# Layer 1 of an interaction tower: weights held still, products moving, the result transposed back

## Chip, core and metric

One core of one Trainium2 chip. The metric is the time of one execution in microseconds (us), the median of several runs.

## What is computed

For 1024 samples, 39 table rows of 16 numbers are looked up; two interaction layers follow, and a small network on top. Cut to what matters:

```python
e = jnp.stack([tbl_0[ids[:, 0]], tbl_1[ids[:, 1]], ...], axis=1)   # 1024 x 39 x 16
X0 = Xi = e
for W in (W0, W1):                       # W0: 39*39 x 128, W1: 39*128 x 128
    z = jnp.einsum('bmd,bnd->bdmn', X0, Xi).reshape(B, 16, -1)
    Xi = jnp.einsum('bdp,po->bod', z, W)
    res.append(Xi)
z = jnp.sum(jnp.concatenate(res, axis=1), axis=-1)                 # 1024 x 256
h = jnp.maximum(jnp.concatenate([z, dense_ctx], axis=1) @ W_top1 + b_top1, 0.0)
h = jnp.maximum(h @ W_top2 + b_top2, 0.0)
y = h @ W_top3
```

All numbers are float32.

## The kernel before

The batch is cut into 8 tiles of 128 samples, a tile into 4 chunks ("quarters", q) of 32 samples, that is 512 columns (sample and d). Chunks are counted through, c = 4t + q. Each engine runs its own program over all chunks; semaphores tie them.

Layer 1 needs, for each column, the products of all pairs of fields. By symmetry seven steps (s = 0 to 6) are enough: in each, VectorE multiplies a block of 117 rows (78 in step 0) by the same rows shifted by s fields (`product`, L402), into a ring of 7 buffers `z_sb`. So product (c, s) waits for step (c, s-7) on TensorE. The blocks `a_sb` and `b_sb` are brought by DMAs on SP's queue (L281 to L302). TensorE multiplies each product by its weights (`weigh`, L628): the 512 columns of `z_sb` are the stationary side, in 4 groups of 128, and the weights `w0_sb` move, 128 columns. The seven steps add up in one bank, `acc[c % 2]`, with columns of the chunk on the partitions, the 128 outputs on the free side, group by group.

After step 6 of a chunk ScalarE copies the bank to `x1g_sb` (`keep_x1g`, L530). TensorE meanwhile runs step 0 of the next chunk, into the other bank, and then multiplies the copy by the tile's fields laid out in blocks (`pair_sums`, L655, 32-row groups; the blocks `xd_sb` come from `turn_x` on TensorE, L641, and `diagonal` on VectorE, L421). ScalarE evicts the four result banks (`keep_g`, L537). From them layer 2's part is summed a tile later in 39 matmuls (`sum_x2`, L668), spread over steps in the table `SUM_AT`, and the network follows: `hidden_1`, `add_context` on VectorE (L431), a relu on ScalarE (`keep_h1`), `hidden_2`, `output`, at the steps named in `H1_AT`, `ADD_AT`, `H2_AT` and `Y_AT`.

The next tile is prepared in between. GpSimd gathers its rows of the large tables (L330). Small tables are looked up by matmuls with a one-hot matrix (`pick_next`, at `PICK_AT`) and a selection on VectorE (`small_select`, at `SELECT_AT`); `repeat` copies the rows, TensorE turns them (`turn_s`, at `TURN_AT`), ScalarE keeps the turned rows (`keep_s`), and SP's loads of the next tile begin. In these tables (q, s) means: after step s of quarter q, in each engine's own program. `context` (L771), at the start, multiplies the 17 context rows by all 1024 samples, 512 at a time.

Of the kernel before, what the change touches and what calls it, by code (L numbers as in the profile page):

```python
# [33 lines left out]
FIELDS, DIM, BATCH, OUT = 39, 16, 1024, 128  # L34
TILE = 128
TILES = BATCH // TILE
CHUNKS = 4
COLS = TILE * DIM // CHUNKS
TURNS = (13, 0, 26)
SHIFTS = list(range(7))  # L40
STEPS = len(SHIFTS)
# [5 lines left out]
GROUPS = 4  # L47
# [8 lines left out]

HOT = 9

SUM_AT = {(1, 5): 4, (1, 6): 4, (2, 1): 4, (2, 2): 4, (2, 5): 4, (2, 6): 4,
          (3, 1): 4, (3, 2): 4, (3, 3): 4, (3, 4): 3}  # L60
H1_AT = [(3, 6), (0, 1)]
ADD_AT = (1, 2)
H2_AT = [(0, 4), (0, 5)]
# [4 lines left out]
LAST_H2_AT = [(3, 4), (3, 5)]  # L68
LAST_Y_AT = (3, 6)

PICK_AT = [(1, 2), (1, 3), (1, 4)]
HOT_AT = (0, 3)
SELECT_AT = [(2, 0), (2, 1), (2, 2)]
REPEAT_AT = (2, 3)
TURN_AT = [(2, 3), (2, 4)]
DIAGONAL_AT = 1
B_GROUPS = [1, 2, 4]
WARM_AFTER = 12

# [11 lines left out]
def build(nc, ctx_t, ids, small_ids, hot_ids, tables, w0_mn, w0_nm, w1, wt1, wt1_rest, wt2, bt2, wt3,  # L91
# [10 lines left out]
    with ExitStack() as ctx:  # L102
        def sbuf(name, shape, dt=f32):
            return ctx.enter_context(nc.sbuf_tensor(name, shape, dt))

        def sem(name):
            return ctx.enter_context(nc.semaphore(name))


        w0_sb = sbuf("w0_sb", [STACK, STEPS, OUT])  # L110
# [5 lines left out]
        ident_sb = sbuf("ident_sb", [128, 128])  # L116
# [17 lines left out]
        a_sb = sbuf("a_sb", [STACK, 2, COLS])  # L134
        z_sb = sbuf("z_sb", [STACK, Z_RING, COLS])

        x1g_sb = sbuf("x1g_sb", [128, 2, GROUPS, OUT])
        xd_sb = sbuf("xd_sb", [128, 2, GROUPS, PAIR, EXT])

# [27 lines left out]
        acc = [ctx.enter_context(nc.psum_tensor(f"acc{k}", [128, COLS], f32)) for k in range(2)]  # L167
# [37 lines left out]
        b_in = [[sem(f"b_in_{side}_{k}") for k in range(len(B_GROUPS))] for side in ("even", "odd")]  # L205
        z_ready = sem("z_ready")
        w0_done = sem("w0_done")
        x1g_ready = sem("x1g_ready")
        xg_turned = sem("xg_turned")
        xd_ready = sem("xd_ready")  # L210
# [13 lines left out]
        def wait(engine, semaphore, value):  # L224

            if value > 0:
                engine.wait_ge(semaphore, value)
# [9 lines left out]
        def banks_before(t):  # L237

            return banks + HOT_BANKS * (t - 1) if t else 0
# [95 lines left out]
        def _(dve):  # L335
# [66 lines left out]
            def product(t, q, s):  # L402

                c = CHUNKS * t + q
                rows, slot = ROWS[s], s % Z_RING

                chunks = c // 2 + 1
                if s == 0:
                    dve.wait_ge(a_in[q % 2], 16 * len(TURNS) * chunks)
                elif s in B_GROUPS:  # L410
                    n = B_GROUPS.index(s)
                    dve.wait_ge(b_in[q % 2][n], 16 * b_group_size(n) * chunks)
                wait(dve, w0_done, STEPS * c + s - Z_RING + 1)
                if SHIFTS[s]:
                    shifted = b_sb[:, q % 2, s - 1, :]
                else:
                    shifted = s_sb[0:rows, t % 2, PART * q:PART * (q + 1), :].rearrange("r b d -> r (b d)")
                nc.vector.tensor_tensor(z_sb[0:rows, slot, :], shifted, a_sb[0:rows, q % 2, :],  # L418
                                        ALU.mult).then_inc(z_ready, 1)
# [18 lines left out]
            def chunk(t, q):  # L438

                c = CHUNKS * t + q  # L440
                for s in range(STEPS):
                    product(t, q, s)
                    if s == DIAGONAL_AT and c:
                        diagonal(c - 1)
                    if (q, s) == ADD_AT and t >= 2:
                        add_context(t - 2)
                    if t + 1 < TILES:
                        if (q, s) == HOT_AT:
                            small_hot(t + 1)
                        if (q, s) in SELECT_AT:  # L450
                            k = SELECT_AT.index((q, s))
                            small_select(t + 1, k, wide[k])
                        if (q, s) == REPEAT_AT:
                            repeat(t + 1)
# [32 lines left out]
        def _(act):  # L487
# [31 lines left out]
            def keep_s(t, n):  # L519

                act.wait_ge(s_turned, 4 * t + n + 1)
                if n == 0:
# [4 lines left out]
                nc.scalar.copy(s_sb[:, t % 2, :, DS * n:DS * (n + 1)],  # L527
                               wide[n][0:HEIGHT, :].rearrange("r (d b) -> r b d", d=DS)).then_inc(s_ready, 1)

            def keep_x1g(c):  # L530

                act.wait_ge(w0_done, STEPS * (c + 1))
                wait(act, g_done, c - 1)
                nc.scalar.copy(x1g_sb[:, c % 2, :, :], acc[c % 2][:, :].rearrange("p (g n) -> p g n", g=GROUPS)  # L534
                               ).then_inc(x1g_ready, 1)
# [16 lines left out]
            def keep_h2(t):  # L552
                act.wait_ge(top_done, 4 * t + 3)
                for k in range(H2 // 128):
                    nc.scalar.activation(h2_sb[:, k, :], top_ps[:, k * TILE:(k + 1) * TILE], ACT.Relu,
                                         bias=bt2_sb[:, k:k + 1]).then_inc(top_ready, 1)
# [5 lines left out]
            def chunk(t, q):  # L562
                c = CHUNKS * t + q
                if c:
                    keep_x1g(c - 1)
                    keep_g(c - 1)
                if q == 0 and t >= 2:
                    keep_h1(t - 2)
                    keep_h2(t - 2)
                if q == 1 and t >= 2:  # L570
                    keep_y(t - 2)
                if q == 2 and t + 1 < TILES:
                    for n in range(4):
                        keep_s(t + 1, n)
                if q == 3 and t + 2 < TILES:
                    far(t + 2)
                if t >= 1 and q == (2 if t == TILES - 1 else 3):
                    keep_z2(t - 1)
# [11 lines left out]

            keep_h1(TILES - 2)
            keep_h2(TILES - 2)
            keep_x1g(CHUNKS * TILES - 1)
            keep_y(TILES - 2)
            act.wait_ge(g_done, CHUNKS * TILES)
# [15 lines left out]
        def _(pe):  # L611
# [16 lines left out]
            def weigh(c, s):  # L628

                pe.wait_ge(z_ready, STEPS * c + s + 1)  # L630
                if s == 0:
                    wait(pe, x1g_ready, c - 1)
                rows, slot = ROWS[s], s % Z_RING
                for g in range(GROUPS):
                    last = nc.tensor.matmul(acc[c % 2][:, g * OUT:(g + 1) * OUT],  # L635
                                            z_sb[0:rows, slot, g * 128:(g + 1) * 128], w0_sb[0:rows, s, :],
                                            start=(s == 0 and g == 0),
                                            stop=(s == STEPS - 1 and g == GROUPS - 1))
                last.then_inc(w0_done, 1)

            def turn_x(t, q):  # L641

# [8 lines left out]
            def pair_sums(c):  # L651

                t, q = divmod(c, CHUNKS)
                pe.wait_ge(x1g_ready, c + 1)
                pe.wait_ge(xd_ready, c + 1)  # L655
                wait(pe, g_ready, PARTS * c)
                if q == 1 and t + 1 < TILES:
                    pe.wait_ge(block_masked, banks_before(t + 2))
                if q == 2 and t + 1 < TILES:
                    pe.wait_ge(s_ready, 4 * (t + 2))  # L660
                for g in range(GROUPS):
                    for r in range(PARTS):
                        part = slice(32 * r, 32 * (r + 1))
                        last = nc.tensor.matmul(wide[r][:, g * PAIR * EXT:(g + 1) * PAIR * EXT],  # L664
                                                x1g_sb[part, c % 2, g, :],
                                                xd_sb[part, c % 2, g, :, :].rearrange("p j m -> p (j m)"),
                                                start=True, stop=True)
                last.then_inc(g_done, 1)  # L668
# [45 lines left out]
            def last_layers(t, q, s):  # L714
# [3 lines left out]
                if t >= 1:  # L718
                    sums = LAST_SUM_AT if last else SUM_AT
                    if at in sums:  # L720
# [36 lines left out]
            def chunk(t, q):  # L757
                c = CHUNKS * t + q
                for s in range(STEPS):
                    weigh(c, s)  # L760
                    if s == 0:
                        if c:
                            pair_sums(c - 1)
                        turn_x(t, q)
                    if t + 1 < TILES:
                        if (q, s) in PICK_AT:
                            pick_next(t + 1, PICK_AT.index((q, s)))
                        if (q, s) in TURN_AT:
                            turn_s(t + 1, TURN_AT.index((q, s)))
                    last_layers(t, q, s)  # L770
# [27 lines left out]
                chunk(t, q)  # L798

            t, u = TILES - 1, (TILES - 1) % 2  # L800
            pair_sums(CHUNKS * TILES - 1)
            sum_x2(t, 0, FIELDS)

# [10 lines left out]
            for k in range(H1 // 128):  # L814
                last = last_hidden_1(1, z2_sb[:, :], k)
                if k % 2:
                    last.then_inc(last_h1_done, 1)
            for half in range(2):
                pe.wait_ge(last_h1_ready, half + 1)
                for k in range(H2 // 128):  # L820
                    for n in (2 * half, 2 * half + 1):
                        last = nc.tensor.matmul(wide[k][:, 0:TILE], wt2_sb[:, n, k * 128:(k + 1) * 128], h1_sb[:, n, :],
                                                start=(n == 0), stop=(n == H1 // 128 - 1))
# [3 lines left out]
            for n in range(H2 // 128):  # L827
                last = nc.tensor.matmul(wide[2][0:1, 0:TILE], wt3_sb[:, n:n + 1], h2_sb[:, n, :],
                                        start=(n == 0), stop=(n == H2 // 128 - 1))
# [54 lines left out]
```

## Time and profile before

| | |
|---|---|
| median of 3 runs | 459.46 us (459.16 to 459.65) |
| profiled execution, time | 460.26 us |
| its span | 458.0 us |
| busy: TensorE, matmuls | 417.6 us (91%) |
| busy: TensorE, weight loads | 396.9 us (87%) |
| busy: GpSimd, VectorE, ScalarE | 245.3, 233.6, 140.5 us (54%, 51%, 31%) |
| mean granted TensorE clock | 0.962 |

A clock of 1.00 is 2.4 GHz, 0.50 is 1.2 GHz. PE is TensorE's matmul side and PEld its weight loads, which overlap matmuls; DVE is VectorE, ACT ScalarE, POOL GpSimd, SP SyncE. A float32 matmul is two instructions in the trace, and a float32 transpose is one. Durations of single matmuls overlap, so what one costs is read from the distance between starts.

### The profile page before, as it was taken

The numbers are of one execution on the slowest core, as the hardware profiler recorded it, in microseconds if no ns is written. First come the engines' busy times: TensorE is split into PE (matmuls) and PEld (weight loads), VectorE is DVE, ScalarE is ACT, GpSimd is POOL, SyncE is SP. The second block draws the span as 40 slices with busy tenths as digits, with TensorE's granted clock in tenths as the row PEclk, the third lists the DMA queues.
The fourth block names the chain that finished last, engine by engine and source line by source line (L and its number), as shares of the span: only waits on it lengthen the run. The fifth ranks groups of instructions, "written<-read, shape, count | busy, mean of one in ns | idle before, by whom it ended". The sixth has DMA issues, their size and how long they took to land.

```text
span 458.0 us, 9995 instructions
## 1 busy us (share of the span) xinstructions
PE 417.6 (91%) x4162; PEld 396.9 (87%) x4162; DVE 233.6 (51%) x407; ACT 140.5 (31%) x254; POOL 245.3 (54%) x235
## 2 busy tenths in 40 slices
PE   0295699889999999999999999999999999999987
PEld 0253599779999899999999999989999999999976
DVE  0292559266835394546645483539354764443210
ACT  1223023422342322332433334232333142322321
POOL 5777777877777777777777787776000000000000
PEclk9986599959999999999999999999999999999999
DMA  6521779988447632775066714763264406640000
GB/s 182 140 63 46 212 226 260 283 249 241 133 124 223 209 113 61 227 218 161 15 199 206 226 30 141 219 199 111 72 230 150 141 14 218 211 148 1 1 1 2
DMA packets 46031, 67.59 MB, mean 148 GB/s; under 512 B 9284, under 2 KB 17216, under 8 KB 45859
## 3 DMA queue, kind: packets, MB, share of 16 engines
q1 hardware_dynamic: 37349, 64.16, 44.1%
q0 software_dynamic: 7392, 1.91, 4.0%
q10 hardware_dynamic: 1246, 0.90, 0.7%
q8 instruction: 33, 0.54, 0.5%
q14 instruction: 11, 0.09, 0.1%
HBM read 13.25 MB, written 0.00 MB: 29 GB/s over the span
## 4 chain that ended last, share of the span: by engine, by line
PE 80%; SPq 12%; DMA 3%; DVE 2%; issue 2%; ACT 1%; DVEq 0%
PE acc L635 38%; PE top_ps L679 13%; PE wide L664 7%; SPq L300 5%; PE wide L745 4%; PE wide L616 3%; PE top_ps L701 3%; PE xg_ps L646 2%; PE acc L776 2%; SPq L307 2%; SPq L296 2%; DMA rest_tables<-in_tbl 2%; PE xg_ps L679 2%; SPq L269 2%; PE top_ps L692 1%
## 5 line engine op out<-in xcount | busy, mean ns | idle before, releaser
L330 POOL DMA_INDIRECT rows_sb<-in_tbl,ids_sb x231 | 245.1, 1061 | 73.5 <-issue 70.1
L635 PE MATMUL acc<-w_sb,z_sb 117*128 117x128 f32 (+1 forms) x1792 | 238.9, 282 | 12.9 <-DVE z_sb L418 12.9
L635 PEld LDWEIGHTS acc<-w_sb,z_sb 117*128 117x128 f32 (+1 forms) x1792 | 220.6, 196 | 16.3 <-issue 10.8
L418 DVE TENSOR_TENSOR z_sb<-b_sb,a_sb 117x512 f32<-117x512 f32 x192 | 129.2, 689 | 106.8 <-PE acc L635 94.6
L541 ACT COPY g_sb<-wide 128x320 f32<-128x320 f32 x124 | 74.4, 753 | 68.3 <-PE wide L664 68.3
L679 PE MATMUL top_ps<-g_sb,w_sb 128*128 128x128 f32 x546 | 72.2, 275 | 0.0
L679 PEld LDWEIGHTS top_ps<-g_sb,w_sb 128*128 128x128 f32 x546 | 66.5, 192 | 0.0
L534 ACT COPY x1g_sb<-acc 128x512 f32<-128x512 f32 x32 | 18.8, 587 | 105.2 <-PE acc L635 105.2
L418 DVE TENSOR_TENSOR z_sb<-s_sb,a_sb 78x512 f32<-78x512 f32 x32 | 22.1, 692 | 36.3 <-DMA a_sb<-s_sb 26.3
L664 PE MATMUL wide<-xd_sb,x1g_sb 32*128 32x80 f32 x1024 | 37.1, 282 | 0.9 <-DVE block_sb L370 0.7
L664 PEld LDWEIGHTS wide<-xd_sb,x1g_sb 32*128 32x128 f32 x1024 | 32.3, 190 | 5.0 <-issue 1.1
L376 DVE TENSOR_REDUCE rows_sb<-block_sb 128x48 f32<-128x480 f32 x27 | 26.2, 971 | 0.9
L527 ACT COPY s_sb<-wide 124x512 f32<-124x512 f32 x30 | 16.2, 589 | 25.6 <-PE wide L616 25.6
L745 PE MATMUL wide<-hot_tables,early_hot 125*128 125x161 f32 (+1 forms) x18 | 4.8, 459 | 19.8 <-DMA rest_tables<-in_tbl 19.8
L745 PEld LDWEIGHTS wide<-hot_tables,early_hot 125*128 125x128 f32 (+1 forms) x18 | 4.6, 323 | 19.8 <-issue 19.8
L745 PE MATMUL wide<-hot_tables,hot_sb 125*128 125x161 f32 (+1 forms) x126 | 20.8, 300 | 0.0
L360 DVE TENSOR_TENSOR row_sb<-small_ids_f,wide 128x3 f32<-128x3 f32 x25 | 3.8, 152 | 32.8 <-PE wide L745 32.8
L616 PE MATMUL wide<-ident_sb,rows_sb 128*124 128x128 f32 x128 | 18.3, 291 | 0.0
L616 PEld LDWEIGHTS wide<-ident_sb,rows_sb 128*124 128x124 f32 x128 | 16.7, 190 | 1.5 <-issue 1.5
L745 PEld LDWEIGHTS wide<-hot_tables,hot_sb 125*128 125x128 f32 (+1 forms) x126 | 17.9, 190 | 0.0
L701 PE MATMUL top_ps<-h_sb,wt_sb 128*128 128x128 f32 x112 | 15.4, 280 | 2.0 <-ACT h_sb L550 2.0
L370 DVE TENSOR_TENSOR block_sb<-wide,row_hot_sb 128x480 f32<-128x480 f32 x25 | 16.4, 657 | 1.0 <-issue 0.2
(71 smaller groups left out, 211.8 us busy)
## 6 DMA issues: line engine op xcount, KB each, us to landing
b_sb<-s_sb SPq DMA_DIRECT2D x192, 234.0 KB
a_sb<-s_sb SPq DMA_DIRECT2D x93, 78.0 KB
hot_ids_sb<-in_hot_ids SPq DMA_DIRECT2D x7, 576.0 KB
rows_sb<-in_tbl,ids_sb POOLq DMA_INDIRECT x231, 3.9
small_ids_sb<-in_small_ids SPq DMA_DIRECT2D x1, 1152.0 KB, 8.8
wt_sb<-in_wt SPq DMA_DIRECT2D x2, 512.0 KB
w_sb<-in_w_mn SPq DMA_DIRECT2D x1, 351.0 KB
w_other<-in_w_nm SPq DMA_DIRECT2D x1, 351.0 KB
```

What stands on the lines that cost most here:

```text
L300: sp.dma_start(b_sb[:, q % 2, k - 1, :], s_sb[SHIFTS[k]:SHIFTS[k] + STACK, t % 2, columns, :].rearrange("r b d -> r (b d)")).then_inc(b_in ...
L330: nc.gpsimd.indirect_dma_start(rows_sb[:, u, f * DIM:(f + 1) * DIM], None, tables[f], bass.IndirectOffsetOnAxis(ap=ids_sb[:, t, f:f + 1], ...
L376: nc.vector.tensor_reduce(rows_sb[:, t % 2, fields.start * DIM:fields.stop * DIM].rearrange("p (f d) -> p f d", d=DIM), block_sb[:, :, :, ...
L418: nc.vector.tensor_tensor(z_sb[0:rows, slot, :], shifted, a_sb[0:rows, q % 2, :], ALU.mult).then_inc(z_ready, 1)
L534: nc.scalar.copy(x1g_sb[:, c % 2, :, :], acc[c % 2][:, :].rearrange("p (g n) -> p g n", g=GROUPS)).then_inc(x1g_ready, 1)
L541: nc.scalar.copy(kept_samples(c)[:, r], summed(r)).then_inc(g_ready, 1)
L616: last = nc.tensor.transpose(wide[n][0:HEIGHT, k * TILE:(k + 1) * TILE], rows[:, DS * n + k, :], ident_sb[:, :])
L635: last = nc.tensor.matmul(acc[c % 2][:, g * OUT:(g + 1) * OUT], z_sb[0:rows, slot, g * 128:(g + 1) * 128], w0_sb[0:rows, s, :], start=(s = ...
L664: last = nc.tensor.matmul(wide[r][:, g * PAIR * EXT:(g + 1) * PAIR * EXT], x1g_sb[part, c % 2, g, :], xd_sb[part, c % 2, g, :, :].rearrang ...
L679: last = nc.tensor.matmul(bank[:, 0:TILE], w1_sb[:, m, :], g_sb[:, t % 2, m, :], start=(m == 0), stop=(m == FIELDS - 1))
L701: last = nc.tensor.matmul(top_ps[:, k * TILE:(k + 1) * TILE], wt2_sb[:, n, k * 128:(k + 1) * 128], h1_sb[:, n, :], start=(n == 0), stop=(n ...
L745: last = nc.tensor.matmul(bank[:, j * WIDTH:(j + 1) * WIDTH], hot[0:lines[f], f * TILE:(f + 1) * TILE], small_table(f), start=True, stop=True)
```

## The change

Layer 1 changes sides. `w0_sb` of a step becomes the stationary side, and the product's 512 columns move, in one matmul a step. The bank then holds the outputs on the partitions and the columns on the free side. What follows needs it the other way, so a new copy on ScalarE (`keep_x1t`) brings it to `x1t_sb`, four new transposes on TensorE (`turn_x1`) write it back, turned, into the same bank, and `keep_x1g` copies it as before, after a new semaphore `x1_turned`. The transposes stand after step 0 of the next chunk. `pair_sums` and `turn_x` move from after step 0 to after step 1; picks, selections, `repeat` and turns each move one step later, `diagonal` from after product 1 to after product 2. The 39 sums are spread over 8 places instead of 10, the first one step later. After the last chunk the transposes stand ahead of the last `pair_sums`.

```diff
-SUM_AT = {(1, 5): 4, (1, 6): 4, (2, 1): 4, (2, 2): 4, (2, 5): 4, (2, 6): 4,
-          (3, 1): 4, (3, 2): 4, (3, 3): 4, (3, 4): 3}
+SUM_AT = {(1, 6): 5, (2, 2): 5, (2, 3): 5, (2, 6): 5, (3, 0): 4, (3, 2): 5, (3, 3): 5, (3, 4): 5}
-PICK_AT = [(1, 2), (1, 3), (1, 4)]
+PICK_AT = [(1, 3), (1, 4), (1, 5)]
-SELECT_AT = [(2, 0), (2, 1), (2, 2)]
-REPEAT_AT = (2, 3)
-TURN_AT = [(2, 3), (2, 4)]
-DIAGONAL_AT = 1
+SELECT_AT = [(2, 1), (2, 2), (2, 3)]
+REPEAT_AT = (2, 4)
+TURN_AT = [(2, 4), (2, 5)]
+DIAGONAL_AT = 2
...
+        x1t_sb = sbuf("x1t_sb", [OUT, COLS])
...
+            def keep_x1t(c):
+
+                act.wait_ge(w0_done, STEPS * (c + 1))
+                wait(act, x1_turned, c)
+                nc.scalar.copy(x1t_sb[:, :], acc[c % 2][:, :]).then_inc(x1t_ready, 1)
+
             def keep_x1g(c):
 
-                act.wait_ge(w0_done, STEPS * (c + 1))
+                act.wait_ge(x1_turned, c + 1)
                 wait(act, g_done, c - 1)
...
                 if c:
+                    keep_x1t(c - 1)
                     keep_x1g(c - 1)
                     keep_g(c - 1)
...
+            keep_x1t(CHUNKS * TILES - 1)
             keep_x1g(CHUNKS * TILES - 1)
...
                 rows, slot = ROWS[s], s % Z_RING
+                nc.tensor.matmul(acc[c % 2][:, :], w0_sb[0:rows, s, :], z_sb[0:rows, slot, :],
+                                 start=(s == 0), stop=(s == STEPS - 1)).then_inc(w0_done, 1)
+
+            def turn_x1(c):
+
+                pe.wait_ge(x1t_ready, c + 1)
                 for g in range(GROUPS):
-                    last = nc.tensor.matmul(acc[c % 2][:, g * OUT:(g + 1) * OUT],
-                                            z_sb[0:rows, slot, g * 128:(g + 1) * 128], w0_sb[0:rows, s, :],
-                                            start=(s == 0 and g == 0),
-                                            stop=(s == STEPS - 1 and g == GROUPS - 1))
-                last.then_inc(w0_done, 1)
+                    last = nc.tensor.transpose(acc[c % 2][:, g * OUT:(g + 1) * OUT],
+                                               x1t_sb[:, g * 128:(g + 1) * 128], ident_sb[:, :])
+                last.then_inc(x1_turned, 1)
...
                     weigh(c, s)
-                    if s == 0:
+                    if s == 0 and c:
+                        turn_x1(c - 1)
+                    if s == 1:
                         if c:
                             pair_sums(c - 1)
                         turn_x(t, q)
...
             t, u = TILES - 1, (TILES - 1) % 2
+            turn_x1(CHUNKS * TILES - 1)
             pair_sums(CHUNKS * TILES - 1)
```

## Rows read from the trace of the kernel before

**Rows 1.** The page: busy time (share, instructions), and granted clock in 40 slices.

```profile
PE 417.6 (91%) x4162; PEld 396.9 (87%) x4162; DVE 233.6 (51%) x407; ACT 140.5 (31%) x254; POOL 245.3 (54%) x235
...
PEclk9986599959999999999999999999999999999999
```

**Rows 2.** The page: the chain that ended last, shares of the span.

```profile
PE 80%; SPq 12%; DMA 3%; DVE 2%; issue 2%; ACT 1%; DVEq 0%
```

**Rows 3.** Stretch 206.20:255.56: length, busy PE PEld DVE ACT POOL, clock, DMA share, GB/s.

```profile
206.20:255.56 49.36, 49.03 (x517) 47.45 (x517) 27.90 (x48) 16.74 (x31) 38.39 (x37) 1.00 0.51 153
```

**Rows 4.** Waits: engine, line, releaser: us in total, times, longest.

```profile
DVE z_sb L418 <- PE acc L635: 104.6, 103, 1.8
...
PE acc L635 <- DVE z_sb L418: 12.9, 2, 9.1
```

**Rows 5.** Timeline, 200 to 240 us: start, us, engine, line, instructions; weight loads.

```profile
220.78 0.97 PEld L635 LDWEIGHTS acc<-w_sb,z_sb 117*128 117x128 f32 x8
...
223.46 0.96 PEld L616 LDWEIGHTS wide<-ident_sb,rows_sb 128*124 128x124 f32 x8
...
224.34 0.97 PEld L635 LDWEIGHTS acc<-w_sb,z_sb 117*128 117x128 f32 x8
```

**Rows 6.** Timeline of weight loads, the context products at the start.

```profile
27.62 0.18 PEld L776 LDWEIGHTS acc<-ctx_sb,wt_ctx 17*128 17x128 f32 x1 [0.24 <-issue]
28.05 0.18 PEld L776 LDWEIGHTS acc<-ctx_sb,wt_ctx 17*128 17x128 f32 x1 [0.24 <-issue]
```

**Rows 7.** Tile acc: the same products, duration in ns, least, median and most.

```profile
L776 PE MATMUL acc<-ctx_sb,wt_ctx x16: 587/784/1056, 27.1 to 36.5; 17*128 17x512 f32 x16
```

**Rows 8.** Timeline, 200 to 240 us: other widths.

```profile
205.75 0.33 PEld L646 LDWEIGHTS xg_ps<-ident_sb,s_sb 39*128 39x128 f32 x4
...
208.63 0.85 PEld L745 LDWEIGHTS wide<-hot_tables,hot_sb 125*128 125x128 f32 x6
...
209.43 1.00 PEld L635 LDWEIGHTS acc<-w_sb,z_sb 117*128 117x128 f32 x8
```

**Rows 9.** Groups by line and form: busy us, mean ns of one, idle before.

```profile
L646 PEld LDWEIGHTS xg_ps<-ident_sb,s_sb 39*128 39x128 f32 x128 | 10.7, 143 | 2.8 <-issue 0.2
```

**Rows 10.** Timeline, 200 to 240 us: from quarter 0 to quarter 1 of a tile.

```profile
202.81 1.95 PE L635 MATMUL acc<-w_sb,z_sb 117*128 117x128 f32 x16
...
203.91 0.59 ACT L534 COPY x1g_sb<-acc 128x512 f32<-128x512 f32 x1 [0.26 <-PE acc L635]
...
204.69 0.98 PEld L664 LDWEIGHTS wide<-xd_sb,x1g_sb 32*128 32x128 f32 x32
```

**Rows 11.** Timeline, 191 to 203 us: the chain ahead of hidden_2.

```profile
196.75 2.76 PEld L635 LDWEIGHTS acc<-w_sb,z_sb 117*128 117x128 f32 x24
...
198.02 0.69 DVE L418 TENSOR_TENSOR z_sb<-b_sb,a_sb 117x512 f32<-117x512 f32 x1 [0.70 <-PE acc L635]
...
200.03 0.97 PEld L701 LDWEIGHTS top_ps<-h_sb,wt_sb 128*128 128x128 f32 x8 [0.52 <-ACT h_sb L550]
```

**Rows 12.** Timeline, 200 to 240 us: a diagonal and the VectorE operation behind it.

```profile
212.48 0.48 DVE L427 TENSOR_TENSOR xd_sb<-xg_ps,consts_sb 128x312 f32<-128x312 f32 x1
212.87 0.15 DVE L360 TENSOR_TENSOR row_sb<-small_ids_f,wide 128x3 f32<-128x3 f32 x1
```

**Rows 13.** Timeline, 84 to 122 us: the first step of tile 1.

```profile
92.76 0.69 DVE L418 TENSOR_TENSOR z_sb<-s_sb,a_sb 78x512 f32<-78x512 f32 x1 [10.04 <-DMA a_sb<-s_sb]
...
93.50 2.07 PE L635 MATMUL acc<-w_sb,z_sb 78*128 78x128 f32 x8 [3.76 <-DVE z_sb L418]
```

**Rows 14.** Stretches, as rows 3: the clock at the context products and before tile 1.

```profile
27.00:29.00 2.00, 2.00 (x7) 0.78 (x6) 1.90 (x5) 0.59 (x1) 1.39 (x3) 1.00 0.06 9
...
92.50:93.00 0.50, 0.00 (x0) 0.00 (x0) 0.24 (x1) 0.00 (x0) 0.43 (x1) 0.50 0.88 225
```

**Rows 15.** Timeline, 424 to 458 us: after the last step of layer 1.

```profile
438.00 0.59 ACT L534 COPY x1g_sb<-acc 128x512 f32<-128x512 f32 x1 [0.27 <-PE acc L635]
...
438.64 0.98 PEld L664 LDWEIGHTS wide<-xd_sb,x1g_sb 32*128 32x128 f32 x32 [0.44 <-ACT x1g_sb L534]
```

More of the change, by code:

```diff
@@ L207, in build @@
         w0_done = sem("w0_done")
+        x1t_ready = sem("x1t_ready")
+        x1_turned = sem("x1_turned")
         x1g_ready = sem("x1g_ready")
```

## The prediction

> **What bounds the kernel now.** I read the page first: TensorE's matmul side is busy for 91% of the span, and its granted clock is at the upper of its two levels (2.4 GHz) in all slices but a few early ones [rows 1]. The chain that ended last is TensorE for 80% [rows 2]. Busy matmul time is no proof, since ends are modelled, so next came one whole tile (128 samples, four chunks): from 206.20 to 255.56 us the clock is 1.00 and TensorE idles 0.33 of 49.36 us [rows 3]. The waits say the same from the other side: VectorE's products wait for TensorE 103 times, 104.6 us in all, but TensorE waits for a product only twice, 12.9 us [rows 4], and both times lie before 94 us. So from tile 1 on the time is the sum of TensorE's issue intervals. DMA, GpSimd, ScalarE and VectorE matter only where one of them makes TensorE wait.
>
> What is an issue interval? In an undisturbed stretch the starts at 220.78 and 223.46 us are 24 instructions apart (a step of layer 1, 8 instructions; a portion of sums, 8; another step, 8): 2.68/24 = 0.1117 us each, 0.893 us a step [rows 5]. A float32 product is two instructions here, so 4 groups make 8. The 0.97 us over eight loads is seven intervals and one load of 0.19; loads overlap products and are no cost in themselves.
>
> **The step itself.** It becomes one product with 512 moving columns, 2 instructions. The trace has this form in the context products, at the full clock: loads at 27.62 and 28.05 us, so 0.43 us an instruction, 0.86 a step [rows 6, 7, 14]. They have 17 rows and not 117. Two more widths test whether columns set the interval. Six picks with 161 columns take 0.80 us (208.63 to 209.43), 0.133 each, against 0.112 with 128; four transposes with 39 columns start about 0.06 apart, (0.33 - 0.14)/3 with 0.14 for one load [rows 8, 9]. From 128 to 161 and to 512 columns that is 0.65 and 0.83 ns a column: the loads are hidden already, and holding w0 stationary saves almost nothing. Four times the columns cost 3.85 times the interval. Saving: 0.893 - 0.86 = 0.033 us a step. Bounds from the reading of 0.43 (0.42 to 0.44): 0.053 to 0.013.
>
> **The transposes.** Each chunk gets four. Eight transposes of the rows take 0.88 us (223.46 to 224.34) [rows 5], one instruction each, so 0.44 us for four, all on TensorE's path. Tiles 1 to 7 have 28 chunks, 196 steps. Transposes: +28 x 0.44 = +12.3. Steps: -196 x 0.033 = -6.5, bounds -10.4 and -2.5.
>
> A rule that speaks against this change: the Trainium skill, "TensorE: Matmul & The Clock Gate", Part 4: PE-mode transpose, says that the clock's upper level doesn't engage for transposes. The row of 0.11 us a transpose, in a tile at a clock of 1.00, speaks against it; by the rule 0.44 would be 0.88, and the time that of rival (c).
>
> **First wait: TensorE for x1t_ready.** Behind it on TensorE stand step 1 and all that follows. ScalarE's copy of a bank takes 0.59 us and is covered by step 0 of the next chunk. After the last steps of quarters 1, 2 and 3 sums or hidden-layer work stand between, some 0.9 us, so it is free. After quarter 0 nothing does. There steps 6 and 0 start their products at 202.81, the copy starts at 203.91 and ends at 204.50 [rows 10]. With steps of 0.86 the place for the next product is at 202.81 + 1.72 = 204.53; the signal comes at 204.55, a load takes an interval of 0.11, so the transposes start at 204.66: 0.13 late, seven times, +0.9. Bounds 0 (the copy starts earlier) and 0.21 each (a load of 0.19).
>
> **Second wait: ScalarE for x1_turned,** with x1g, the four evictions of the sums and hidden-layer work queued behind it. The last transpose ends 0.61 us after the first starts (three intervals and a product's latency of 0.275, which is 1.95 less 15 intervals [rows 10]); the copy takes 0.59, hand-overs 0.09: 1.29. TensorE has in the meantime 0.44 of transposes and 0.86 of step 1, 1.30, and the sums begin about 0.09 later than their place anyway (204.69, against 202.81 + 16 x 0.1117 = 204.60 [rows 10]). Cost 0, cover 0.1 us; if it is gone, each 0.1 us costs 2.8 us over 28 chunks.
>
> **What moves by a step.** Sums, picks, selections, turns and evictions move together, so their distances stay. SP's loads for the next tile follow a signal one step later, 0.9 us; the products run up to seven steps ahead of TensorE, which waited for none after 94 us [rows 4], so 0. GpSimd's gathers wait for the same turn, with two buffers: 0. Layer 2 has 39 sums a tile either way.
>
> One distance doesn't stay. The diagonal goes from behind product 1 to behind product 2. In quarter 1 add_context follows product 2 and now stands behind the diagonal, and TensorE waits for this chain: steps 2 to 4 of quarter 0 start loading at 196.75, the next load has its place at 196.75 + 3 x 0.893 = 199.43, but hidden_2 starts at 200.03: 0.60 us lost. Product 2 starts at 198.02, released by step 2; product, add_context, relu and hand-overs take 2.01 us [rows 11]. The diagonal takes 0.48 alone, 0.39 with another operation behind it [rows 12]. New start: 196.75 + 3.28 + 0.39 - 0.03 (step 2 now ends 0.43 + 0.59 [rows 7] after its first product starts, before 0.78 + 0.275) = 196.75 + 3.64, against a place at + 2.58: 1.06 lost, 0.46 more. Tiles 2 to 7 have it: +2.8. Bounds 0 (the diagonal hidden after all) and 3.5 (0.48 and more hand-overs).
>
> **Start and end.** Tile 0 is free: TensorE waits 3.76 us for tile 1's first product, and VectorE there for a DMA [rows 13]; the extra 0.2 us a chunk goes in. The clock is 0.50 from 92.5 us until the ninth slice of the page ends, 103 us [rows 1, 14], so the first transposes of tile 1 cost twice: +0.4. At the end nothing covers the copies: between the start of the copy at 438.00 and the sums at 438.64 [rows 15] come a second copy, 0.59, the transposes, 0.61, and hand-overs, 0.09: +1.3.
>
> **Sum.** 12.3 - 6.5 + 0.9 + 2.8 + 0.4 + 1.3 = +11.2 us. On the profiled execution, 460.26 us (span 458.0), that is 471.5; the median of the runs is 0.8 below it, so 470.7.
>
> **Rivals.**
> (a) The clock doesn't fall at 92.5 us, as TensorE ends tile 0 later and idles less. The stretch to 103 has 9.6 us at half speed, so up to 4.8 us come back, less what the b loads hold up: 466 to 468. For: the clock fell only 1 us before the idle ended. Against: the idle shrinks by well under 1 us.
> (b) Both new waits are exposed in each chunk, by a load that can't be drawn ahead of a wait or a late copy: 0.2 us x 28 = 5.6 to twice that, 476 to 482. For: cover of 0.1 us. Against: three of four first waits have 0.9 us to spare.
> (c) Transposes run at half speed, 0.44 x 28 = 12.3 more: 483. Against: 0.88 for eight [rows 5]. The skill's rule above belongs here.
> (d) Not slower: the weight loads, not the columns, set the interval. By the slope from 39 to 128 columns, (112 - 60)/89 = 0.58 ns, 512 columns take 0.33 us, a step 0.67, and 196 x 0.223 = 43.7 come back against 17.7 for all else: 433.5. It decides where a step saves 17.7/196 = 0.09, from 0.40 us an instruction down. Against: 0.43 in the context products [rows 6], and 161 columns [rows 8].
> The skill, same page, section "Back-to-back issue gap", speaks for (d): 81 ns for 128 columns and 131 for 512 in a stream of loads and products. An estimate by that page's ratio, a step of 0.36 us, is 373 us; the trace's ratio is 3.85, so the rule gets a small part of (d)'s chance.
> (e) The clock falls during the wide products: it did so while the context products ran, in the third and fourth slice [rows 1]. Held through seven tiles it would double some 345 us, about 815. Against: those use 17 of 128 rows, and other work stands between here.
>
> **How the numbers follow.** Forecast 71%, (a) 9%, (b) 10%, (c) 3%, (d) 5%, (e) 2%. The range takes the step's bounds (-3.9, +4.0), those of the waits, (a), and the near part of (b): 464 to 478. A measurement can tell about 0.2%, 0.9 us. Faster is (d), 5%; the same, a chance meeting of low bounds, 2%; slower 93%.
>
> **What would show it.** Layer 1: 448 matmul instructions instead of 1792, 0.43 us apart, and 128 new transposes, 0.11 apart. Copies of layer 1's banks double to 64. The wait before hidden_2 grows from 0.60 to about 1.06 us, with the diagonal between product 2 and add_context. A whole tile takes some 50.8 us instead of 49.36. From the first copy after the last step 1.9 us pass to the sums instead of 0.64. Wrong would be a step under 0.80 us, TensorE idling at each chunk's first wait, or a clock under 1.00 after 103 us.

## The result, and the profile after

The changed kernel takes 467.39 us, median of 4 runs (463.9 to 470.05), against 459.33 us (459.16 to 459.65, 4 runs): a ratio of 1.017, interval 1.0096 to 1.0245. Its executions lie further apart than those of before, so it ran again beside 20 runs of before (e8 below): 468.45 us against 459.43, 1.0201, interval 1.018 to 1.0222. That is +9.0 us: slower, as both intervals lie above 1, by about 2%, and inside the range. 470.7 us was forecast, 3.3 us above the first median and 2.2 above the second. The profiled execution takes 465.94 us (span 464.1), one of the shorter ones, 5.7 us above that of before.

The page of the kernel after, busy time, granted clock and chain, beside [rows 1] and [rows 2]:

```profile
PE 421.4 (91%) x2946; PEld 281.2 (61%) x2946; DVE 233.4 (50%) x407; ACT 158.7 (34%) x286; POOL 258.1 (56%) x235
...
PEclk9976599899999999999999999999999999999999
...
PE 69%; POOL 19%; issue 6%; DMA 2%; DVE 2%; ACT 2%; DVEq 0%
```

Weight loads fall from 396.9 to 281.2 us and TensorE has 1216 instructions fewer, yet its matmul side is as busy as before. The loads were hidden, so their going frees nothing. ScalarE has 18 us more: the copies that double. The ninth slice, at half clock before, is at full clock now. The chain goes through GpSimd's gathers early on; the end of this section comes to that.

The tile `acc`, kernel after: products and transposes (count, ns least/median/most, first and last start, forms), and ScalarE's new copy.

```profile
L644 PE MATMUL acc<-z_sb,w_sb x448: 589/592/1221, 48.6 to 442.2; 117*128 117x512 f32 x128, 78*128 78x512 f32 x22
L651 PE MATMUL acc<-ident_sb,x1t_sb x128: 270/273/330, 60.2 to 443.9; 128*128 128x128 f32 x128
L536 ACT COPY x1t_sb<-acc x32: 585/585/587, 59.5 to 442.8; 128x512 f32<-128x512 f32 x32
```

The counts are those forecast. What decides is one whole tile, and the start. Stretches of the kernel after (length, busy PE PEld DVE ACT POOL, clock, DMA share, GB/s), the first from one hidden_2 to the next, as [rows 3] has a whole tile of before:

```profile
199.91:250.39 50.48, 49.70 (x364) 33.69 (x364) 27.91 (x49) 19.04 (x34) 39.51 (x37) 1.00 0.51 155
...
81.00:82.00 1.00, 1.00 (x6) 1.00 (x6) 1.00 (x3) 0.12 (x1) 0.69 (x2) 0.50 1.06 280
...
85.00:86.00 1.00, 1.00 (x6) 0.52 (x5) 0.87 (x2) 0.96 (x2) 1.00 (x1) 1.00 1.00 353
...
93.00:94.00 1.00, 1.00 (x3) 0.38 (x3) 0.21 (x1) 0.00 (x0) 0.69 (x2) 1.00 0.73 234
```

A tile takes 50.48 us instead of 49.36, at full clock. TensorE idles 0.78 us of it instead of 0.33.

The timeline of the kernel after, 195 to 240 us: the chain ahead of hidden_2, as [rows 11]; the step from quarter 0 to quarter 1, as [rows 10]; and four transposes that wait for nothing.

```profile
196.38 2.74 PE L644 MATMUL acc<-z_sb,w_sb 117*128 117x512 f32 x6
...
197.51 0.69 DVE L420 TENSOR_TENSOR z_sb<-b_sb,a_sb 117x512 f32<-117x512 f32 x1 [2.69 <-PE acc L644]
...
198.12 0.48 DVE L429 TENSOR_TENSOR xd_sb<-xg_ps,consts_sb 128x312 f32<-128x312 f32 x1
...
198.51 0.68 DVE L437 TENSOR_TENSOR h_sum<-top_ps,ctx_h 128x512 f32<-128x512 f32 x1
...
199.23 0.63 ACT L558 ACTIVATE h_sb<-h_sum 128x512 f32<-128x512 f32 x1 [1.69 <-DVE h_sum L437]
...
199.91 1.16 PE L715 MATMUL top_ps<-h_sb,wt_sb 128*128 128x128 f32 x8 [0.79 <-ACT h_sb L558]
...
200.90 1.02 PE L644 MATMUL acc<-z_sb,w_sb 117*128 117x512 f32 x2
...
202.66 1.89 PE L644 MATMUL acc<-z_sb,w_sb 117*128 117x512 f32 x4
...
203.72 0.58 ACT L536 COPY x1t_sb<-acc 128x512 f32<-128x512 f32 x1 [0.23 <-PE acc L644]
...
204.35 0.42 PEld L651 LDWEIGHTS acc<-ident_sb,x1t_sb 128*128 128x128 f32 x4 [0.64 <-ACT x1t_sb L536]
204.38 0.63 PE L651 MATMUL acc<-ident_sb,x1t_sb 128*128 128x128 f32 x4
...
204.85 1.02 PE L644 MATMUL acc<-z_sb,w_sb 117*128 117x512 f32 x2
...
205.80 0.98 PEld L678 LDWEIGHTS wide<-xd_sb,x1g_sb 32*128 32x128 f32 x32 [0.76 <-ACT x1g_sb L542]
...
216.62 0.60 PE L651 MATMUL acc<-ident_sb,x1t_sb 128*128 128x128 f32 x4
...
217.06 1.02 PE L644 MATMUL acc<-z_sb,w_sb 117*128 117x512 f32 x2
```

Six products take 2.74 us: less the last one's 0.59, five intervals of 0.43, so 0.86 us a step as forecast. The transposes take 217.06 - 216.62 = 0.44 us. The diagonal stands between product 2 and add_context and costs 0.39 us there. After six intervals hidden_2 had its place at 196.38 + 2.58 = 198.96. The step behind it starts at 200.90, and eight intervals of 0.1117 before that is 200.01: 1.05 us are lost, where [rows 11] lost 0.60. (The first product behind the wait is recorded at 199.91, together with its load and 0.1 us ahead of that, so the shown idle of 0.79 is too small.) At the quarter's step the transposes should begin at 202.66 + 4 x 0.43 = 204.38 and the next product at 204.82; it starts at 204.85. The first wait costs 0.03 us, not 0.13. The copy behind the transposes costs nothing: the sums' place is at 204.85 + 0.86 = 205.71, they begin 0.09 later, as in [rows 10].

The end, and the start. Timeline of the kernel after, 430 to 464 us and 37 to 84 us:

```profile
442.83 0.58 ACT L536 COPY x1t_sb<-acc 128x512 f32<-128x512 f32 x1 [0.23 <-PE acc L644]
...
444.80 0.98 PEld L678 LDWEIGHTS wide<-xd_sb,x1g_sb 32*128 32x128 f32 x32 [0.91 <-ACT x1g_sb L542]
...
79.57 0.98 DVE L399 COPY rows_sb<-rows_sb 128x1248 f32<-128x1248 f32 x1 [5.46 <-DMA rows_sb<-in_tbl,ids_sb]
...
80.73 1.97 PE L626 MATMUL wide<-ident_sb,rows_sb 128*124 128x128 f32 x8 [3.80 <-DVE rows_sb L401]
```

At the end 1.97 us lie between the first copy and the sums, where [rows 15] had 0.64: +1.33, as forecast. The start went another way. The gathers of tile 1's rows landed late in this execution, VectorE waited 5.46 us for them, and TensorE idled 3.80 us inside tile 0, not ahead of tile 1 as in [rows 13]. The clock read 0.50 at 81 us, right after that idle, and was back at 1.00 by 85 us, while [rows 1] and [rows 14] have it low from 92.5 to 103. Tile 1 then starts at full clock.

In tile 1 the gathers hold TensorE once more. The kernel after, the chain that ended last in order of time (start, us, what), and below it a line of the waits (us in total, times, longest):

```profile
115.57 6.63 DMA rows_sb<-in_tbl,ids_sb
123.29 1.14 PE wide L626 x8
...
PE wide L626 <- DVE rows_sb L401: 4.4, 2, 3.8
```

At 123.29 us TensorE turns tile 2's rows, after a second wait of 0.59 us for them, and up to there the chain runs through GpSimd's gathers. So until 123 us the gathers and not TensorE set the time of this execution, and the three groups of transposes that the change puts into tile 1 before that point (3 x 0.44 = 1.3 us) add nothing to it. In the profile of before these rows are copied by 120.2 us, and TensorE, which had run at half clock, turns them at 124.85 without a wait.

The marks of hidden_2 lie at 150.67, 200.03 and so on to 397.47 us before, and at 149.42, 199.91 and so on to 401.86 after, five tiles on. So the change is 1.25 us ahead at the first mark, loses (50.49 - 49.36) x 5 = 5.65, and 1.71 behind the last one: 6.1 us, the difference of the two spans.

### The profile page after: what moved, and what is told of

Read it like the earlier page. It is cut to its first block, busy times and chain, and to the rows that moved or that the text cites. A ratio compares the mean times of both kernels' runs of the same rounds, so it can differ in the third digit from the quotient of the medians.

```text
span 464.1 us, 7626 instructions
## 1 busy us (share of the span) xinstructions
PE 421.4 (91%) x2946; PEld 281.2 (61%) x2946; DVE 233.4 (50%) x407; ACT 158.7 (34%) x286; POOL 258.1 (56%) x235
## 4 chain that ended last, share of the span: by engine, by line
PE 69%; POOL 19%; issue 6%; DMA 2%; DVE 2%; ACT 2%; DVEq 0%
PE acc L644 31%; POOL rows_sb L332 19%; PE top_ps L693 12%; PE wide L678 6%; PE top_ps L715 3%; PE wide L759 3%; PE acc L651 3%; PE wide L626 2%; PE xg_ps L660 2%; PE xg_ps L693 2%; PE top_ps L705 2%; DMA rows_sb<-in_tbl,ids_sb 1%; PE top_ps L706 1%; ACT h_sb L558 1%; DVE h_sum L437 1%
## 5 line engine op out<-in xcount | busy, mean ns | idle before, releaser
L332 POOL DMA_INDIRECT rows_sb<-in_tbl,ids_sb x231 | 257.9, 1116 | 73.4 <-issue 70.1
L644 PE MATMUL acc<-z_sb,w_sb 117*128 117x512 f32 (+1 forms) x448 | 227.7, 610 | 8.4 <-DVE z_sb L420 8.4
L644 PEld LDWEIGHTS acc<-z_sb,w_sb 117*128 117x128 f32 (+1 forms) x448 | 74.0, 194 | 38.4 <-issue 34.5
L693 PEld LDWEIGHTS top_ps<-g_sb,w_sb 128*128 128x128 f32 x546 | 69.3, 192 | 24.2 <-issue 23.5
L693 PE MATMUL top_ps<-g_sb,w_sb 128*128 128x128 f32 x546 | 70.4, 275 | 0.0
L536 ACT COPY x1t_sb<-acc 128x512 f32<-128x512 f32 x32 | 18.7, 585 | 73.5 <-PE acc L644 73.5
L626 PEld LDWEIGHTS wide<-ident_sb,rows_sb 128*124 128x124 f32 x128 | 18.2, 192 | 14.0 <-issue 8.0
L651 PEld LDWEIGHTS acc<-ident_sb,x1t_sb 128*128 128x128 f32 x128 | 15.0, 140 | 18.2 <-issue 10.1
L759 PEld LDWEIGHTS wide<-hot_tables,hot_sb 125*128 125x128 f32 (+1 forms) x126 | 19.5, 189 | 10.1 <-issue 10.1
L626 PE MATMUL wide<-ident_sb,rows_sb 128*124 128x128 f32 x128 | 19.1, 300 | 4.4 <-DVE rows_sb L401 4.4
L715 PEld LDWEIGHTS top_ps<-h_sb,wt_sb 128*128 128x128 f32 x112 | 14.1, 191 | 13.6 <-ACT h_sb L558 10.3
L651 PE MATMUL acc<-ident_sb,x1t_sb 128*128 128x128 f32 x128 | 19.7, 276 | 0.1
```

The source lines that it names most:

```text
L332: nc.gpsimd.indirect_dma_start(rows_sb[:, u, f * DIM:(f + 1) * DIM], None, tables[f], bass.IndirectOffsetOnAxis(ap=ids_sb[:, t, f:f + 1], ...
L536: nc.scalar.copy(x1t_sb[:, :], acc[c % 2][:, :]).then_inc(x1t_ready, 1)
L626: last = nc.tensor.transpose(wide[n][0:HEIGHT, k * TILE:(k + 1) * TILE], rows[:, DS * n + k, :], ident_sb[:, :])
L644: nc.tensor.matmul(acc[c % 2][:, :], w0_sb[0:rows, s, :], z_sb[0:rows, slot, :], start=(s == 0), stop=(s == STEPS - 1)).then_inc(w0_done, 1)
L651: last = nc.tensor.transpose(acc[c % 2][:, g * OUT:(g + 1) * OUT], x1t_sb[:, g * 128:(g + 1) * 128], ident_sb[:, :])
L693: last = nc.tensor.matmul(bank[:, 0:TILE], w1_sb[:, m, :], g_sb[:, t % 2, m, :], start=(m == 0), stop=(m == FIELDS - 1))
```

## The experiments

Theory: TensorE's issue intervals set the time from tile 1 on. The exchange of sides gains 0.033 us a step, the transposes cost 0.44 us a chunk, the diagonal's new place delays hidden_2. Rivals: the loads set the interval (d), half clock for transposes or wide products (c, e), waits in each chunk (b). Beside e1 to e4 the kernel before took 458.79 us (13 runs), beside e5 to e8 459.43 (20), beside e9 and e10 458.66 (20). Fences with two lines show the first hidden_2 matmul of two tiles in a row, from the timeline of TensorE's matmuls; their distance is a whole tile.

**e1, the exchange of sides alone.** Before with the new `weigh`; no copy, no transposes, so the sums take numbers that are not turned.

```diff
-                for g in range(GROUPS):
-                    last = nc.tensor.matmul(acc[c % 2][:, g * OUT:(g + 1) * OUT],
-                                            z_sb[0:rows, slot, g * 128:(g + 1) * 128], w0_sb[0:rows, s, :],
...
+                nc.tensor.matmul(acc[c % 2][:, :], w0_sb[0:rows, s, :], z_sb[0:rows, slot, :],
+                                 start=(s == 0), stop=(s == STEPS - 1)).then_inc(w0_done, 1)
```

> The kernel before with the two sides of layer 1's product exchanged and nothing else; the copy, the transposes and the move by a step are absent, so layer 2 gets untransposed numbers. Theory of the sum: 0.86 us a step instead of 0.893, 196 steps on the path, so 453 us (452 to 455), a whole tile 48.5 us instead of 49.36. Rival that the weight loads set the interval: a step of 0.67 us or less, 416 us. Rival that the clock falls during wide products: granted clock under 1.00 after 103 us.

454.19 us (453.79 to 454.5), 0.9903 (0.9875 to 0.993). e1, hidden_2:

```profile
197.15 1.16 PE L697 MATMUL top_ps<-h_sb,wt_sb 128*128 128x128 f32 x8 [0.40 <-ACT h_sb L550]
...
245.65 1.16 PE L697 MATMUL top_ps<-h_sb,wt_sb 128*128 128x128 f32 x8 [0.40 <-ACT h_sb L550]
```

A tile of 48.50 us, 0.86 below before. That is 28 steps x 0.033 = 0.93 less 0.07: the steps ahead of hidden_2 end 0.10 us earlier and the chain that it waits for only 0.03. At a clock of 1.00 the wide products gain under 1%. Rival (d), which needs 0.09 us a step to come out even, falls, and (e) too.

**e2, the new order alone.** Before with the new tables, and sums and turns behind step 1; sides as before.

```diff
-DIAGONAL_AT = 1
+DIAGONAL_AT = 2
...
-                    if s == 0:
+                    if s == 1:
```

> The kernel before with the whole new order (sums, picks, selections, turns and diagonal one step later, 39 sums at 8 places) but layer 1 as it was. Theory: the wait before hidden_2 grows from 0.60 to about 1.06 us a tile in six tiles, +2.8; output now stands directly behind turn_x, which saves a change of weights of 0.2 us a tile, -1.2; so about 461 us (460 to 462). Rival that the order is free or gains time: 459.4 us or less, hidden_2 waits 0.60 us.

459.81 us (457.02 to 466.18), 1.0016 (0.9984 to 1.0048): not to be told from no change by its time. e2, hidden_2:

```profile
198.79 1.16 PE L700 MATMUL top_ps<-h_sb,wt_sb 128*128 128x128 f32 x8 [0.79 <-ACT h_sb L549]
...
248.34 1.16 PE L700 MATMUL top_ps<-h_sb,wt_sb 128*128 128x128 f32 x8 [0.72 <-ACT h_sb L549]
```

A tile of 49.55 us, 0.19 above before. The diagonal alone should have cost 0.39, so something in the new order gives back 0.2; e9 finds it.

**e3, the diagonal back in its place.** After, with one number changed.

```diff
-DIAGONAL_AT = 2
+DIAGONAL_AT = 1
```

> The changed kernel with the diagonal back behind product 1. Theory: the wait before hidden_2 shrinks by the diagonal, 0.39 us, in six tiles, -2.4 us; a whole tile takes 50.1 us instead of 50.49. Rival that the diagonal is hidden and the wait has another cause: 50.49 us a tile, idle of TensorE before hidden_2 unchanged at 0.79 us.

465.33 us (463.75 to 468.42), 1.017 (1.0126 to 1.0214) against before; the two medians alone give 1.014. e3, hidden_2:

```profile
197.30 1.16 PE L715 MATMUL top_ps<-h_sb,wt_sb 128*128 128x128 f32 x8 [0.40 <-ACT h_sb L558]
...
247.40 1.16 PE L715 MATMUL top_ps<-h_sb,wt_sb 128*128 128x128 f32 x8 [0.40 <-ACT h_sb L558]
```

50.10 us a tile, 0.38 less than after, and the shown wait falls from 0.79 to 0.40. The diagonal's place is that part of the loss.

**e4, every transpose twice.** After.

```diff
-                for g in range(GROUPS):
+                for g in [*range(GROUPS), *range(GROUPS)]:
```

> The changed kernel with each of the four transposes of a chunk issued twice. Theory: 0.44 us a chunk at full clock on TensorE's path, 1.76 a tile, so a tile of 52.25 us instead of 50.49, and some 12.8 us more in all, 476 to 484. Rival that transposes run at half the clock: 0.88 a chunk, a tile of 54 us. Rival that they are hidden in waits: 50.5 us a tile.

480.97 us (477.08 to 484.09), 1.0478 (1.0404 to 1.0551). e4, hidden_2, and the eight transposes of one chunk:

```profile
152.92 1.16 PE L715 MATMUL top_ps<-h_sb,wt_sb 128*128 128x128 f32 x8 [0.79 <-ACT h_sb L558]
...
205.15 1.16 PE L715 MATMUL top_ps<-h_sb,wt_sb 128*128 128x128 f32 x8 [0.79 <-ACT h_sb L558]
...
209.62 1.07 PE L651 MATMUL acc<-ident_sb,x1t_sb 128*128 128x128 f32 x8
```

52.23 us a tile: 1.74 us more, 0.435 a chunk, 0.109 a transpose, at a clock of 1.00. So the transposes of the change cost 28 x 0.435 = 12.2 us, and rival (c) falls.

**e5, TensorE kept busy between tiles 0 and 1.** Before, with 15 products into a bank that is free there; their result is not used. It asks what the half clock after 92.5 us costs, for rival (a).

```diff
+            def fill():
+
+                pe.wait_ge(x1g_ready, CHUNKS - 1)
+                for k in range(15):
+                    nc.tensor.matmul(acc[0][:, 0:OUT], w0_sb[:, 1, :], w0_sb[:, 2, :], start=True, stop=True)
...
                 chunk(t, q)
+                if (t, q) == (0, CHUNKS - 1):
+                    fill()
```

> The kernel before with 15 products of layer 1's weights with each other (30 instructions, 3.35 us, into a bank that is not read before it is written anew) on TensorE between tile 0 and tile 1, where it idles 3.76 us. Theory that the clock's fall there costs 3 to 4.5 us, which the changed kernel kept in its profile: the clock stays 1.00 at 92.5 us, and the time is 454 to 456.5 us, at most where the gathers land early. Rival that DMAs set the pace of tile 1 anyway: 459 us with the clock at 1.00. Rival that this idle isn't what lowers the clock: 0.50 from 92.5 to 103 us as before.

460.04 us (456.08 to 463.6), 1.0027 (1.0 to 1.0054): the expected gain isn't there. The profiled execution is the shortest one, 456.08 us. e5, timeline:

```profile
89.61 3.51 PE L801 MATMUL acc<-w_sb 117*128 117x128 f32 x30
...
146.87 1.16 PE L701 MATMUL top_ps<-h_sb,wt_sb 128*128 128x128 f32 x8 [0.33 <-ACT h_sb L550]
```

e5, a stretch where [rows 14] has no work and a clock of 0.50:

```profile
92.00:93.00 1.00, 1.00 (x12) 1.00 (x11) 1.00 (x2) 0.00 (x0) 0.78 (x1) 1.00 0.81 263
```

In this execution the clock holds ahead of tile 1 (it read 0.50 earlier, from 71.4 to 74.9 us), and the first mark comes at 146.87 us, 3.8 before that of before (150.67). Of that, 0.5 is an earlier start of tile 1 (92.96 instead of 93.50 us). From there to the mark pass 53.91 us instead of 57.17: 3.3 us, about what the fall cost in the profile of before. That the filler prevented it isn't shown: in the profile of e9, whose program is that of before up to tile 2, the clock reads 1.00 from 60 to 110 us without a filler, with idles of 2.80 us in tile 0 and 0.78 ahead of tile 1, and the first mark comes at 147.91. The median doesn't gain. A likely reason is that executions differ in the start: where the gathers are late, as in the profile after and in that of e6 (5.28 us of idle in tile 0, none ahead of tile 1), the filler's 3.4 us are only added. That is argued from those profiles; no profile of a long execution of e5 was taken.

**e6 and e7, add_context one step earlier,** in before and in after. If hidden_2's wait is the chain through product 2, it goes, and with it 0.60 us a tile before and 1.06 after.

```diff
-ADD_AT = (1, 2)
+ADD_AT = (1, 1)
```

> The kernel before with add_context behind product 1 of quarter 1, not product 2. Theory: hidden_2's wait hangs on product 2's release; add_context can then start about 1 us earlier, at the end of hidden_1, so the 0.60 us vanish in six tiles, a whole tile takes 48.75 us and the time falls by 3.6, to 455.5 us. Rival that the wait is ScalarE's, behind the four evictions: 49.36 us a tile.

> The changed kernel with add_context behind product 1 of quarter 1, ahead of product 2 and the diagonal. Theory: the 1.06 us before hidden_2 vanish in six tiles, a whole tile takes 49.43 us instead of 50.49, and the time falls by 6.4 to about 461 us, still above the kernel before, since the transposes remain. Rival that another wait takes its place (evictions ahead of relu on ScalarE): 50 us a tile or more.

e6: 455.61 us (453.05 to 457.55), 0.9909 (0.9883 to 0.9935). e7: 462.84 us (460.3 to 465.63), 1.0064 (1.0037 to 1.009) against before, and 5.6 us below after, which ran beside it (e8). e6, hidden_2:

```profile
149.41 1.06 PE L701 MATMUL top_ps<-h_sb,wt_sb 128*128 128x128 f32 x8
...
198.17 1.06 PE L701 MATMUL top_ps<-h_sb,wt_sb 128*128 128x128 f32 x8
```

e7, hidden_2:

```profile
151.62 1.05 PE L715 MATMUL top_ps<-h_sb,wt_sb 128*128 128x128 f32 x8
...
201.04 1.06 PE L715 MATMUL top_ps<-h_sb,wt_sb 128*128 128x128 f32 x8
```

No idle stands ahead of hidden_2 any more. Tiles of 48.76 and 49.42 us: 0.60 and 1.06 less, as worked out from the chains.

**e8, after again,** for its spread and for the place of the early idle.

> The changed kernel once more, for the spread of 463.9 to 470.1 us. Theory: where the gathers of tile 1 land late, TensorE idles within tile 0 and the clock falls for some 4 us; where they land early, it idles ahead of tile 1 and the clock falls for some 10; so the time goes with the mean clock, and a run at 0.964 takes about 470 us, one at 0.974 about 464. Rival: the times have no relation to the mean clock.

468.45 us (465.19 to 470.23, 5 runs), 1.0201 (1.018 to 1.0222). Over all nine executions of the kernel after, the time goes with the mean granted clock, from 463.9 us at 0.974 to 470.2 at 0.959, which fits a clock that is low early on for a longer or a shorter time. e8, timeline and two stretches of the profiled execution (465.19 us):

```profile
92.19 1.13 PE L644 MATMUL acc<-z_sb,w_sb 78*128 78x512 f32 x2 [2.14 <-DVE z_sb L420]
```

```profile
94.00:96.00 2.00, 2.00 (x10) 0.50 (x13) 2.00 (x4) 0.53 (x1) 1.70 (x2) 0.50 0.79 208
...
98.00:100.00 2.00, 2.00 (x6) 0.92 (x5) 2.00 (x4) 2.00 (x4) 1.57 (x2) 1.00 0.75 250
```

Here the idle is split: 1.93 us in tile 0 and 2.14 ahead of tile 1, with the clock low soon after and up again by 98 us, not 103. So the same kernel has its early idle in either place. No execution near 470 us left a profile; which idle makes those stays open.

**e9, the output one step earlier.** Before, where the output stands behind a full step of 8 instructions; in after, by the new order, it stands directly behind `turn_x`.

```diff
-Y_AT = (1, 1)
+Y_AT = (1, 0)
```

> The kernel before with output one step earlier, so that it stands directly behind turn_x, as in the changed kernel, and not behind a full step. Theory: a full step ahead of output's narrow weights costs 0.2 us, behind turn_x it costs none; a whole tile takes 49.16 us instead of 49.36, six tiles, -1.2 us, 458.2 us. Rival that the 0.2 us belongs to output itself wherever it stands: 49.36 us a tile.

457.64 us (454.56 to 462.45), 0.9962 (0.9931 to 0.9993). e9, hidden_2:

```profile
147.91 1.16 PE L701 MATMUL top_ps<-h_sb,wt_sb 128*128 128x128 f32 x8 [0.33 <-ACT h_sb L550]
...
197.08 1.16 PE L701 MATMUL top_ps<-h_sb,wt_sb 128*128 128x128 f32 x8 [0.33 <-ACT h_sb L550]
```

Before, timeline of TensorE's matmuls: the step behind the turns in quarter 0, and quarter 1 around the output (L710):

```profile
194.97 1.16 PE L635 MATMUL acc<-w_sb,z_sb 117*128 117x128 f32 x8
195.97 0.39 PE L691 MATMUL top_ps<-g_sb,wt_sb 128*128 128x128 f32 x2
...
205.76 0.44 PE L646 MATMUL xg_ps<-ident_sb,s_sb 39*128 39x39 f32 x4
206.13 1.16 PE L635 MATMUL acc<-w_sb,z_sb 117*128 117x128 f32 x8
207.22 0.60 PE L710 MATMUL top_ps<-h_sb,wt_sb 128*1 128x128 f32 x4
```

A tile of 49.17 us, 0.19 below before. Ahead of the output a step takes 207.22 - 206.13 = 1.09 us instead of 0.89. Half of that isn't the output's doing: with other products behind it, the step behind the turns takes 195.97 - 194.97 = 1.00 us too. A step behind the output takes 0.99 (207.75 to 208.74). In e9 the output follows the turns after 0.37 us, as the step does here, and only what stands behind the output is 0.1 longer (16 instructions in 1.89 us, 203.70 to 205.59, instead of 1.79). So the turns and the output, side by side, save two of these three lots of 0.1 us. The new order of the change brings this 0.2 us along, and with the diagonal's 0.39 it makes e2's 0.19.

**e10, e6 and e9 together, in before.**

```diff
-ADD_AT = (1, 2)
+ADD_AT = (1, 1)
...
-Y_AT = (1, 1)
+Y_AT = (1, 0)
```

> The kernel before with both table entries moved, add_context behind product 1 and output behind turn_x. Theory: both add up, a whole tile of 48.55 us, 454.3 us, faster than both kernels. Rival that output, one step earlier, now waits for hidden_2's relu: 48.75 us a tile or more.

454.49 us (451.55 to 457.35), 0.9904 (0.9869 to 0.994). e10, hidden_2:

```profile
144.85 1.06 PE L701 MATMUL top_ps<-h_sb,wt_sb 128*128 128x128 f32 x8
...
193.42 1.06 PE L701 MATMUL top_ps<-h_sb,wt_sb 128*128 128x128 f32 x8
```

48.57 us a tile, 0.79 below before: both gains, whole. The sides stay as they were, and this version beats both kernels.

## Why the prediction was right, and where it was wrong

By its own terms, in us (tiles 1 to 7; hidden_2 and the output in six of them):

| step | forecast | measured | from |
|---|---|---|---|
| 28 x 4 transposes | +12.3 | +12.2 | e4: 0.435 a chunk |
| 196 steps | -6.5 | -6.5 | e1: 0.93 a tile |
| first wait | +0.9 | +0.2 | after: 0.03 a tile |
| second wait | 0 | 0 | after: sums 0.09 behind their place |
| wait ahead of hidden_2 | +2.8 | +2.8 | after, e3, e7: 1.05 to 1.06 instead of 0.60 |
| output behind the turns | not seen | -1.2 | e9: 0.2 a tile, in six |
| end | +1.3 | +1.3 | after: 1.97 instead of 0.64 |
| start | +0.4 | varies | see below |

A tile by these terms: 49.36 + 1.74 - 0.93 + 0.03 + 0.46 - 0.20 = 50.46 us; the trace has 50.48 and 50.49. The forecast was 50.8.

**The reading that bore the result** was that columns and not loads set the interval. It rested on 17-row products and on the picks of 161 columns [rows 6, 8]; the 117-row products have the same 0.43 us, and e1 shows it alone. The Trainium skill, "TensorE: Matmul & The Clock Gate", section "Back-to-back issue gap", has a sustained stream of loads and products with 512 columns at 131 ns against 81 with 128, a ratio of 1.6. Here the ratio is 0.43/0.1117 = 3.85, and the measurement decides.

**The transposes** cost, each, what the transposes of the rows cost in [rows 5]. The Trainium skill, same page, Part 4: PE-mode transpose, has the clock's upper level not engage for transposes. In e4 they take 0.109 us each at a granted 1.00.

**Two steps missed within the tiles.** "0.13 late, seven times, +0.9" had the copy start 1.10 us after the products (it was 203.72 - 202.66 = 1.06) and a load of 0.11 behind its signal (the transposes start 0.03 behind their load). So 0.03 us is left; the bound of 0, a copy that starts earlier, had named this. The other was "move together, so their distances stay": the output, which doesn't move, gets another neighbour when the turns move up to it, and 0.2 us a tile are gained. That is the same kind of reading that found the diagonal's new neighbour; it was made for one operation and not for this one. Together 0.7 + 1.2 = 1.9 us, and 11.2 less 1.9 is 9.3, against 9.0 measured.

**The start** was described wrongly for the profiled execution. "The clock is 0.50 from 92.5 us until [...] 103" didn't happen there: the idle lay in tile 0. Nor did "from tile 1 on the time is the sum of TensorE's issue intervals" hold there: the gathers, put at 0, set the time until 123 us. Rival (a) had the clock outcome, by another cause than it named, late gathers instead of a longer tile 0. The first median, 467.39 us, lies in its 466 to 468, so the time alone doesn't part it from the forecast, with which it shares all other terms. From profile to profile the terms above the start's row sum to 8.8 us and the spans differ by 6.1, so the start gave back 2.7 in that execution; how much of it is the shorter time at half clock and how much the gathers hid isn't shown. Over all executions the median leaves 9.0 - 8.8 = 0.2 for it, near the forecast's 0.4; but single executions lie 6 us apart, so this confirms nothing and may be luck. Rival (b) falls: three first waits of a tile are free and the fourth takes 0.03. What was named as wrong, a step under 0.80 us, an idle at each chunk's first wait, a clock under 1.00 after 103 us, was not seen.

## What to carry to other kernels

Where weight loads already run beside products, holding the weights still saves only the little that four instructions have above one with four times the columns (here 4% of the step). Price each added transpose at the full issue interval, whatever the size of the loads that go away. When a block of work moves by a step, go through every operation that stays too, on each engine's own queue, and ask who stands ahead of it now: here that was worth +0.39 us a tile at one place and -0.20 at another, and two operations moved ahead by a step in the kernel before were worth 0.79 us a tile, not far from the 0.93 of the exchange, with nothing to pay for it.

## What the runs showed of the hardware

In the kernel before, a step of eight float32 instructions takes 0.89 us; directly behind the four turns of 39 columns it takes 1.00, behind the output's products with one-column weights 0.99, and between the two 1.09. Directly behind the turns the output pays nothing; why wasn't tried. The loads of the new transposes (L651) take 0.14 us and those of the row transposes (L626) and the products (L644) 0.19, while the intervals of both kinds of transposes are 0.11. After an idle of 3.76 us ahead of tile 1 the granted clock read 0.50 from 92.5 to 102.7 us in the profile of before, after one of 3.80 us in tile 0 from 80.9 to 84.3 in that of after, and after one of 2.80 us in tile 0 of e9 it stayed at 1.00. And the same gathers release tile 1's rows at different times in different executions, 75.4 us in the profile of before and 79.6 in that of after, which puts TensorE's idle ahead of tile 1 or into tile 0. Whether the 6 us between executions of one kernel begin there isn't shown.
